# Part of the shared expert placed ahead of the routed experts, and the token sums on VectorE and TensorE

## The diff under test

Tiles 0 to 5 of the shared expert are computed between the last routing and the first routed expert; their results (base included) overwrite `base_in` in SBUF. Tiles 6 to 13 stay behind the experts. The normalised rows are read from `xn2_dram` into 14 tiles `xs`, so that statistics and normalisation in the tail fall away. Of the token sums DVE does 8 to 4 to 2, PE adds the last two and the kept tile by three identity matmuls in a bank, and ACT writes the bank to `p_sum`; GpSimd has no part in the tail. A buffer of `parts` is loaded again when PE has read it.

```diff
+SHARED = range(0, 6), range(6, CT)
+SHARED_FIRST = 4
+SUM_BANK = 1, 7
 # sync: base and normalised rows, in front of the last routing's stores and behind the experts' loads
+            def load_base(tiles):
+                for i in tiles:
+                    sp.dma_start(xs[i][:], xn2_dram[i * P:(i + 1) * P, :]).then_inc(s_base_in, 16)
+                    sp.dma_start(base_in[i][:], base[i * P:(i + 1) * P, :]).then_inc(s_base_in, 16)
+            sp.wait_ge(s_o, len(PASSES) * H)
...
+            load_base(SHARED[0])
             for step, b in END:
                 finish(step, b)
...
-            for i in range(CT):
-                sp.dma_start(base_in[i][:], base[i * P:(i + 1) * P, :]).then_inc(s_base_in, 16)
+            load_base(SHARED[1])
...
-                    sp.wait_ge(s_p_pair, QC * NQ + 2 * (i - NC + 1))
+                    sp.wait_ge(s_p_all, B + i - NC + 1)
 # tensor
+            def shared(tiles, i):
+                if i == tiles.start:
+                    pe.wait_ge(s_base_in, 32 + 32 * tiles.stop)
+                if i in tiles:
+                    turn_base(i)
+                if i - 1 in tiles:
+                    shared_in(i - 1)
+                if i - 2 in tiles:
+                    shared_turn(i - 2)
+                    shared_down(i - 2)
             for step, b in END:
                 finish(step, b)
+            pe.wait_ge(s_rounds, 1)
+            for i in range(SHARED[0].stop + 2):
+                shared(SHARED[0], i)
...
+            def add_up(i):
+                k = p_in[i % NC]
+                pe.wait_ge(s_sh_kept, B + i + 1)
+                pe.wait_ge(s_p_add, B + 2 * i + 2)
...
+                parts_left = base_in[i][:], k[:, 0, :], k[:, 1, :]
+                for n, part in enumerate(parts_left):
+                    m = pe.matmul(bank[SUM_BANK[i % 2]][:], ident[:], part, start=(n == 0), stop=(n == len(parts_left) - 1))
+                m.then_inc(s_p_all, 1)
+            first = SHARED[1].start
+            for i in range(first, first + SHARED_FIRST):
+                shared(SHARED[1], i)
+            for i in range(CT):
+                add_up(i)
+                shared(SHARED[1], first + SHARED_FIRST + i)
 # vector: shared_product of tiles 0 to 5 ahead of the experts; in the tail
+            def add_parts(i):
...
                 dve.tensor_tensor(k[:, 0:4, :], k[:, 0:4, :], k[:, 4:8, :], ALU.add).then_inc(s_p_add, 1)
+                dve.wait_ge(s_p_add, B + 2 * i + 1)
+                dve.tensor_tensor(k[:, 0:2, :], k[:, 0:2, :], k[:, 2:4, :], ALU.add).then_inc(s_p_add, 1)
-                dve.bn_stats(base_stats[:, i, :], base_in[i][:]).then_inc(s_bn2, 1)
-                dve.bn_aggr(base_mean[:, i, :], base_stats[:, i, :]).then_inc(s_bn2, 1)
-                dve.tensor_tensor(o[:], o[:], bank[5 + i % 3][:], ALU.add).then_inc(s_p_sum, 1)
 # scalar
+            def keep_base(i):
+                act.wait_ge(s_sh_out, NQ + i + 1)
+                act.activation(base_in[i][:], bank[5 + i % 2][:], ACT.Copy).then_inc(s_sh_kept, 1)
             act.wait_ge(s_route, NR * B)
+            for i in range(SHARED[0].stop + 3):
+                shared(SHARED[0], i)
...
-                act.activation(xs[i % 2][:], base_in[i][:], ACT.Identity, bias=base_shift[:, i:i + 1],
-                               scale=base_scale[:, i:i + 1])\
+                act.activation(p_sum[i % NC][:], bank[SUM_BANK[i % 2]][:], ACT.Copy).then_inc(s_p_sum, 1)
 # gpsimd
-                pool.tensor_tensor(k[:, 0:2, :], k[:, 0:2, :], k[:, 2:4, :], ALU.add).then_inc(s_p_pair, 1)
...
-                pool.tensor_tensor(o[:], k[:, 0, :], k[:, 1, :], ALU.add).then_inc(s_p_pair, 1)
```

More of the change, by code:

```diff
@@ L241, in build @@
         tanh_quarter = kept("tanh_quarter", [P, 1])
[L242 to L245, removed]
         shared_gate = [kept(f"shared_gate{i}", [P, 2]) for i in range(2)]
@@ L323, in build @@
         p_sum = [kept(f"p_sum{i}", [P, C]) for i in range(NC)]
-        xs = [kept(f"xs{i}", [P, C]) for i in range(2)]
-        xs_t = [kept(f"xs_t{i}", [P, CJ, P]) for i in range(2)]
         sh_t = [kept(f"sh_t{i}", [P, I]) for i in range(2)]
@@ L334, in build @@
         base_in = [kept(f"base_in{i}", [P, C]) for i in range(CT)]
+        xs = [kept(f"xs{i}", [P, C]) for i in range(CT)]
+        xs_t = [kept(f"xs_t{i}", [P, CJ, P]) for i in range(2)]
         l_entry = kept("l_entry", [TR, 3])
@@ L387, in build @@
         s_sh_tr, s_sh_out, s_sh_tanh, s_sh_wt, s_sh_v, s_sh_w = s_qp, s_qd, s_hk_hi, s_qd_hi, s_hk_lo, s_qd_lo
-        s_shift, s_p_pair, s_p_add, s_p_sum, s_base_in = s_inv, s_radd, s_xlow, s_x2, s_zero
+        s_sh_kept, s_p_all, s_p_add, s_p_sum, s_base_in = s_xhi, s_xt, s_xlow, s_x2, s_zero
         s_p_out, p_out_from = s_x[:NC], 16 * B // NX
@@ L624, in load_rows @@
                     .then_inc(s_rows[x % NROW], 16)
+            def load_base(tiles):
[3 more added lines that the diff above has]
+            sp.wait_ge(s_o, len(PASSES) * H)
+            for i in range(2):
+                sp.wait_ge(s_xn2_st[i], 16 * B1 // 2)
+                sp.wait_ge(s_base_st[i], 16 * (2 * GB if i == 0 else B1 - 2 * GB))
+            load_base(SHARED[0])
             for step, b in END:
@@ L913, in tensor, with turn_base, shared_in, shared_turn @@
                 project_out(g if g < NG - 1 else NG)
+            def turn_base(i):
+                if i:
+                    pe.wait_ge(s_x2t, B + i)
+                for j in range(CJ):
+                    m = pe.transpose(bank[0][:, j * P:(j + 1) * P], xs[i][:, j * P:(j + 1) * P], ident[:])
+                m.then_inc(s_x2tr, 1)
+            def shared_in(i):
+                pe.wait_ge(s_x2t, B + i + 1)
+                if i >= 2:
+                    pe.wait_ge(s_sh_w, NQ + i - 1)
+                for j in range(CJ):
+                    m = pe.matmul(bank[2 + i % 2][:, 0:1 + 2 * I], xs_t[i % 2][:, j, :], token_w[:, j, E:E + 1 + 2 * I],
+                                  start=(j == 0), stop=(j == CJ - 1))
+                m.then_inc(s_token, 1)
+            def shared_turn(i):
+                pe.wait_ge(s_sh_w, NQ + i + 1)
+                if i:
+                    pe.wait_ge(s_sh_wt, NQ + i)
+                pe.transpose(bank[4][:, 0:P], sh_w[i % 2][:], ident[:]).then_inc(s_sh_tr, 1)
+            def shared_down(i):
+                pe.wait_ge(s_sh_wt, NQ + i + 1)
+                if i >= 2:
+                    pe.wait_ge(s_sh_kept, B + i - 1)
+                pe.matmul(bank[5 + i % 2][:], sh_wt[i % 2][:], shared_out[:], start=True, stop=False)
+                pe.matmul(bank[5 + i % 2][:], ident[:], base_in[i][:], start=False, stop=True).then_inc(s_sh_out, 1)
+            def shared(tiles, i):
[8 more added lines that the diff above has]
+                    shared_down(i - 2)
             for step, b in END:
                 finish(step, b)
+            pe.wait_ge(s_rounds, 1)
+            for i in range(SHARED[0].stop + 2):
+                shared(SHARED[0], i)
             def turn(x):
@@ L944, in down @@
                 pe.wait_ge(s_inner, 4 * (x + 1))
+                if x == 0:
+                    pe.wait_ge(s_sh_kept, B + SHARED[0].stop)
                 for t in range(tiles):
@@ L974, in tensor @@
             behind_loop(pe, body)
-            def turn_base(i):
-                pe.wait_ge(s_nm2, B + i + 1)
+            def add_up(i):
+                k = p_in[i % NC]
+                pe.wait_ge(s_sh_kept, B + i + 1)
+                pe.wait_ge(s_p_add, B + 2 * i + 2)
                 if i >= 2:
[L979 to L1014, removed]
+                    pe.wait_ge(s_p_sum, B + i - 1)
@@ L1308, in vector, with shared_product @@
                 finish(step, b)
+            def shared_product(i):
+                gate, up = (bank[2 + i % 2][:, 1 + k * I:1 + (k + 1) * I] for k in range(2))
+                weight = shared_gate[i % 2]
+                dve.wait_ge(s_sh_tanh, NQ + 2 * (i + 1))
+                dve.scalar_tensor_tensor(weight[:, 1:2], weight[:, 0:1], 1.0, tanh_quarter[:], ALU.add, ALU.mult)\
+                   .then_inc(s_sh_v, 1)
+                dve.scalar_tensor_tensor(sh_v[i % 2][:], sh_t[i % 2][:], 1.0, gate, ALU.add, ALU.mult).then_inc(s_sh_v, 1)
+                dve.wait_ge(s_sh_v, NQ + 2 * (i + 1))
+                if i >= 2:
+                    dve.wait_ge(s_sh_tr, NQ + i - 1)
+                dve.scalar_tensor_tensor(sh_w[i % 2][:], sh_v[i % 2][:], weight[:, 1:2], up, ALU.mult, ALU.mult)\
+                   .then_inc(s_sh_w, 1)
+            dve.tensor_scalar(tanh_quarter[:], tanh_g[:, 1:2], 0.25, None, ALU.mult).then_inc(s_pad, 1)
             dve.tensor_tensor(excess[:], bank[7][0:1, E:2 * E], caps[:], ALU.subtract).then_inc(s_rounds, 1)
@@ L1319, in vector @@
             dve.tensor_copy(rounds[:], most[:, 2:3]).then_inc(s_rounds, 1)
+            dve.wait_ge(s_pad, 6)
+            for i in SHARED[0]:
+                shared_product(i)
             def turn(x):
@@ L1390, in add_four @@
```

(85 more changed lines are left out.)

## The computation

```python
# x: 16 x 112 tokens of 512; 64 routed experts, 8 per token; one shared expert
x = x + tanh(g_xattn) * xattn(layernorm(x), ctx)      # x after this line is the "base"
h = layernorm(x)
W = softmax of the 8 largest of (h @ gate_w.T), zero elsewhere
out = sum over e of W[:, e] * (silu(h @ gate_e.T) * (h @ up_e.T)) @ down_e.T
sh  = (silu(h @ sh_gate_w.T) * (h @ sh_up_w.T)) @ sh_down_w.T
out = out + sigmoid(h @ sh_gate1_w.T) * sh
x = x + tanh(g_ffn) * out
```

## Where the time went without the edit

| | |
|---|---|
| time, median of 3 (lowest to highest) | 1736.2 us (1727.61 to 1742.14) |
| the profiled execution's own time, and its span | 1741.36 us, 1739.5 us |
| busy, share of the span: PE, DVE, ACT, POOL | 86%, 68%, 39%, 53% |
| TensorE clock granted, mean | 0.937 of full |
| chain that ended last: POOL p_in L1779, POOL p_sum L1783 | 2%, 1% of the span |
| loads of `parts` into p_in | 14 of 2048.0 KB, median 10.4 us from issue to landing |

### Profiler output for the unedited kernel

The page is one execution under the profiler, slowest core; times in us unless marked ns, Lnnn a source line. Parts: engine busy times, 40 slices in busy tenths (PEclk is TensorE's granted clock), DMA queues, the critical chain, the costliest instruction groups (busy, mean ns, idle before and its releaser), DMA issues. The chain is left out here.

```text
span 1739.5 us, 24948 instructions
## 1 busy us (share of the span) xinstructions
PE 1490.4 (86%) x7674; PEld 1200.4 (69%) x7674; DVE 1176.1 (68%) x2542; ACT 684.3 (39%) x1563; POOL 925.9 (53%) x915
## 2 busy tenths in 40 slices
PE   7998989997999999799999797753888988898684
PEld 5776877775787776687777576633777877787552
DVE  5877980888990589793388765532556776677697
ACT  2333760111770111572011454401556666666431
POOL 4554540477550277651167630334566767667478
PEclk9999999999999999999999999875889999899897
DMA  7888105554104555102665023154678888888896
GB/s 241 303 300 289 44 6 186 182 170 116 31 6 137 181 174 149 35 15 86 188 177 164 15 83 126 55 167 130 187 236 270 305 276 290 266 265 274 323 359 279
DMA packets 157229, 308.05 MB, mean 177 GB/s; under 512 B 31391, under 2 KB 66809, under 8 KB 155257
## 3 DMA queue, kind: packets, MB, share of 16 engines
q1 hardware_dynamic: 131752, 241.76, 41.9%
q0 software_dynamic: 25344, 64.69, 12.0%
HBM read 236.72 MB, written 71.80 MB: 177 GB/s over the span
## 5 line engine op out<-in xcount | busy, mean ns | idle before, releaser
L1682 POOL TENSOR_TENSOR q_rope<-q_rope,q_sin 128x448 f32<-128x448 f32 x192 | 219.5, 1172 | 152.9 <-DVE q_sin L1096 152.7
L1688 POOL TENSOR_TENSOR prob<-prob,row_inv 128x375 f32<-128x375 f32 x201 | 162.7, 813 | 135.5 <-DVE row_inv L1118 135.5
L1749 POOL DMA_INDIRECT parts<-y_sb,t_rows x140 | 145.1, 1036 | 111.4 <-ACT y_sb L1601 76.4
L772 PE MATMUL bank<-q_rope,m_w 128*128 128x448 f32 x384 | 163.1, 562 | 32.7 <-DVE q_tl L1102 20.1
L1742 POOL DMA_INDIRECT x_g<-xn_dram,t_rows x140 | 152.6, 1090 | 47.9 <-issue 43.2
L1703 POOL DMA_INDIRECT table<-entry,pos_i x128 | 124.8, 975 | 80.5 <-DVE count L1206 50.2
L1096 DVE TENSOR_TENSOR q_sin<-bank,sin_q 128x448 f32<-128x448 f32 (+1 forms) x256 | 157.8, 617 | 4.0
L1476 ACT ACTIVATE prob<-bank,row_max 128x375 f32<-128x375 f32 x224 | 128.6, 574 | 40.3 <-DVE row_max L1110 33.4
L797 PE MATMUL bank<-ident,prob 128*125 128x128 f32 x672 | 117.8, 286 | 25.8 <-DVE prob_t1l L1131 10.0
L1110 DVE TENSOR_REDUCE row_max<-bank 128x1 f32<-128x375 f32 x224 | 119.2, 533 | 25.7 <-PE bank L676 22.7
L1161 DVE SCALAR_TENSOR_TENSOR x_sb<-bank,tanh_g,x_sb 112x512 f32<-112x512 f32 x16 | 11.1, 741 | 184.1 <-PE bank L676 184.1
(11 more groups left out here) (297 smaller groups left out, 4639.8 us busy)
## 6 DMA issues: line engine op xcount, KB each, us to landing
w_gu<-in_w_gu SPq DMA_DIRECT2D x64, 512.0 KB
p_in<-parts SPq DMA_DIRECT2D x14, 2048.0 KB, 10.4
w_dp<-in_w_dp SPq DMA_DIRECT2D x64, 256.0 KB
m_w<-m_dram SPq DMA_DIRECT2D x48, 192.0 KB
wq_s0h<-wq_dram SPq DMA_DIRECT2D x24, 256.0 KB
wq_s0l<-wq_dram SPq DMA_DIRECT2D x24, 256.0 KB
wq_s1h<-wq_dram SPq DMA_DIRECT2D x24, 256.0 KB
wq_s1l<-wq_dram SPq DMA_DIRECT2D x24, 256.0 KB
```

Of the source, the lines that this page charges most:

```text
L772: m = pe.matmul(bank[5][:, 0:GT], m_w[n % NW][:, c, :], q_rope[h % 2][:, c, :], start=(c == 0), stop=(c == QC - 1))
L1682: pool.tensor_tensor(o[:, c, :], o[:, c, :], q_sin[:, c, :], ALU.add).then_inc(s_radd, 1)
L1688: pool.tensor_tensor(prob[i][:], prob[i][:], row_inv[:, i:i + 1].to_broadcast([P, L]), ALU.mult)\
L1749: pool.indirect_dma_start(parts, bass.IndirectOffsetOnAxis(ap=t_rows[x % NROW][0:size, t, 1:2].bitcast(I32), axis=0), y_sb[x % NY][t][0:si ...
```

## Forecast, written ahead of the run

The prediction took DMA traffic to bound the tail: 77 us from an effective start near 1637.5, plus an 11 us last chain, ending near 1725, not 1739.5. With 14.5 us off the tail and nothing in the gap: 1721 us, range 1710 to 1734.

## Measured

Slower: a run takes 1.6% more time than it did.

The changed kernel takes 1762.8 us (median of 10, 1755.11 to 1770.37) against 1734.95 for the kernel before (median of 10, 1727.61 to 1745.08): ratio 1.0156, 95% interval 1.0124 to 1.0187. It is slower by about 1.6%, where 1721 us was forecast. The profiled execution took 1763.4 us, its span is 1761.6. The profiled execution of the kernel before, 1741.36 us, lay 6.4 above its median, so the two spans differ by 22.1 us and not by 27.9.

What follows compares the result with a forecast made beforehand.

Steps and rivals of the forecast that it cites:

- The gain that was forecast: Whole kernel: 14.5 us off the tail and nothing in the gap, giving 1721 us.
- That the traffic is the floor of the tail: Tail: without GpSimd it comes down to its traffic and no further, 33 MB at 428 GB/s, 77 us.
- a last chain of 11: Tail, behind the last load: VectorE's addition and its half, three matmuls, a copy and the last store, estimated at 11 us.
- That neither VectorE nor TensorE holds the loads up, with four buffers between,: Tail: VectorE needs some 4.3 us per tile, TensorE 6.5, against 5.5 of traffic; four buffers keep loads from being held up.
- TensorE's 6.5 us a round: Tail: TensorE's time per tile while shared tiles remain, 6.5 us against 5.5 of traffic.
- That six tiles take 31.4 us in the gap: Gap before the first expert: six shared tiles take 31.4 us, from old tail step times, and end near 1197.
- That the second expert was late anyway, so the gap costs nothing,: Gap: first expert starts later, second near 1211 as before; gap put at 0, between 2 gained and 6 lost.
- The rival named, a clock that stays low in the gap,: Gap: twice the TensorE time, six tiles about 55 us, experts 21 late, about 1743 us; slower by over 1%: chance 0.06.

## Afterwards

### Why the prediction was wrong

The kernel became slower, 1762.8 us against 1734.95, through two causes. In the tail the engines' program orders closed into a ring of 10.3 us a tile, so that 109.1 us were spent where 100.9 had been before. In the gap between the last routing and the first expert the six shared tiles took 49.2 us and the second expert's products began 14.2 us later, of which the experts won back 3.4. With the six tiles left out and TensorE and ScalarE one step further ahead of the sums the ratio to the kernel before was 0.9997 (0.9974 to 1.002), so against the kernel before these two account for the loss. The gain that was forecast is not there even so: that kernel takes as long as the one before, and with fewer shared tiles.

**That the traffic is the floor of the tail** was right: 33 MB at 428 GB/s, 77 us, and a last chain of 11. With the tail's shared tiles left out it measured 87.5 us at 427 GB/s and a DMA share of 1.01. The Trainium skill, page "DMA: Bandwidth & Descriptors", section "Specifications", puts the fabric's ceiling at 435 GB/s; the trace, with 427, agrees.

**That neither VectorE nor TensorE holds the loads up, with four buffers between,** is the step of the tail that failed. The forecast added up each engine's work per tile (4.3 us on VectorE, 6.5 on TensorE) and trusted the buffers for the rest. But VectorE had to form the product of shared tile 9 before it might add the parts of tile 1, the product needed TensorE's products for tile 9, and those stood in TensorE's order behind the sum of tile 0. Buffers full of landed parts do not help an engine whose next instruction in order waits for another. VectorE was busy 4.13 us of ten there, and the transfers fell to 252 GB/s. Moving TensorE's and ScalarE's shared steps one ahead of the sums, a change of one number, cut a round from 10.3 to 7.3 us and the tail to 94.5. The Trainium skill, page "TensorE: Matmul & The Clock Gate", section "Architectural detail: the array is 16× 32×32, not 1× 128×128", says that VectorE's and ScalarE's queues are strict first-in first-out; the idle VectorE beside landed tiles agrees.

**TensorE's 6.5 us a round** was a little small: with the ring cut it measured 7.3 (2.6 for the three sums and 4.75 for a shared tile). Both are above the 5.5 us of traffic, and the buffers did not hide that: the chain of waits stayed on TensorE through these rounds, and the tail took 94.5 us, 7.0 more than with its shared tiles left out. So even without the ring the tail gained 6.4 us on the old one and not the 14.5 of the forecast.

**That six tiles take 31.4 us in the gap** failed too. The figure came from the old tail, where ScalarE answers at once. In the gap ScalarE's next instruction came 2.2 to 5.7 us late four times, 14.6 us in all, with hardly anything in the profile to wait for. Behind 6.7 and 6.3 us without work TensorE's granted clock was 0.50, the lower of its two levels (1185 to 1189 and 1203 to 1207 us): a tile's output products and base took it 3.8 us instead of 2.0, twice. The two make up most of the 17.8 us by which the stretch was longer. These delays come with GpSimd's indirect transfers: with the gathers held back until the tiles were done they were gone from 1188 us on, the tiles followed each other at 4.76 us, as forecast (4.75), and three delays of 3.8 us came back as soon as the gathers were issued. The trace of before already had two of them, 4.3 and 6.5 us, while the first rows were gathered.

**That the second expert was late anyway, so the gap costs nothing,** rested on those 31.4 us. Its 22.7 us from the first expert's turn to the second's products held those same delays and a wait for the second expert's rows; in the changed kernel that distance is 11.1 us, so 11.5 of the 25.7 us that the first expert lost came back and 14.2 did not. With the six tiles left out the second expert began 63.2 us behind the normalised rows, as before (62.2).

**The rival named, a clock that stays low in the gap,** came nearest in size, 1743 us, by luck: it gave the gap alone 21 us and knew no loss in the tail, and its mechanism was not the one found. The granted clock was indeed 0.67 from 1170 to 1190 us and 0.82 from 1190 to 1210, but TensorE stood idle for ScalarE; with the gathers held it was 0.96 from 1188 to 1210. The low clock went with the delays and was not what began them.

What stays open is through what the indirect transfers delay ScalarE: the profile names no releaser, and no run tells a late semaphore from a late instruction. Among the changed kernel's transfers from 1165 to 1225 us there is no packet of the profile's instruction queues, so a reload of instructions is not seen there. Delays during the scatters were not taken away.

### What to carry to other kernels

Busy sums per engine and buffers give a lower bound; before trusting it, walk one round along every engine's program order and see whether an instruction that nothing waits for stands ahead of one that all wait for. When two streams share two engines, let the producer of the side stream run at least one step further ahead than its consumer, as the edit did that cut the ring here. And a gap that another engine fills with indirect transfers was not empty here: take the price of work put there from rows in that same gap.

### What the runs showed of the hardware

ScalarE's delays of 2 to 10 us without a releaser stood in every profile where GpSimd issued scatters or gathers back to back (some 1.24 us apart); some ended up to 3.6 us behind the last of these. In the kernel with held gathers none fell between 1188 and 1210, where GpSimd issued nothing, and three of 3.8 us came with the gathers behind. VectorE's addition of 128x2048 took 2.29 us once GpSimd was out of the tail, against 3.22 on average in the old tail, beside GpSimd's additions. The one core moved 427 GB/s for 55 us on end.
